# Linear attention with the joint of its batches spread over the next batch, and a mixture's change of layer with bias sums in pairs and w2 rounded on ScalarE

**Trace summary.** How to read it: one execution, slowest core, us unless ns; L and a number is a source line. 1 busy time by engine, 2 the same in 40 slices (tenths; PEclk the granted TensorE clock), 3 DMA queues, 4 the chain that set the end, 5 groups by cost and what they waited for, 6 DMA issues and landing times. The chain is left out here.

```text
span 2509.8 us, 42158 instructions
## 1 busy us (share of the span) xinstructions
PE 2187.9 (87%) x11340; PEld 1454.7 (58%) x11340; DVE 1896.6 (76%) x4319; ACT 1558.0 (62%) x3013; POOL 854.5 (34%) x748
## 2 busy tenths in 40 slices
PE   5889778777999989699989999999997588888878
PEld 3444445543333333388878877887886355656547
DVE  4778888877887788487788777768876677777756
ACT  2444322215777777578768867877886366666654
POOL 1222133340000000255565655546555233333331
PEclk8999998987999999899999999999998699999989
DMA  3000000000000000110010001000000000000001
GB/s 84 1 0 0 1 0 0 0 1 1 1 2 0 1 0 0 34 34 0 1 34 0 0 1 34 0 0 1 1 0 1 17 18 21 19 21 19 22 5 34
DMA packets 22491, 25.77 MB, mean 10 GB/s; under 512 B 4029, under 2 KB 12874, under 8 KB 22346
## 3 DMA queue, kind: packets, MB, share of 16 engines
q1 hardware_dynamic: 18314, 20.79, 3.1%
q10 hardware_dynamic: 4032, 3.38, 0.5%
HBM read 13.67 MB, written 2.10 MB: 6 GB/s over the span
## 5 line engine op out<-in xcount | busy, mean ns | idle before, releaser
L1442 ACT ACTIVATE a_probs<-a_bank 128x512 f32<-128x512 f32 (+3 forms) x1024 | 480.1, 521 | 178.2 <-PE a_bank L1257 84.4
L1963 ACT ACTIVATE moe_h<-moe_bank,moe_bias 128x512 f32<-128x512 f32 x512 | 344.7, 681 | 89.2 <-PE moe_bank L1871 88.8
L1639 DVE TENSOR_REDUCE a_maxima<-a_best_scores 128x2 f32<-128x1024 f32 x256 | 304.1, 1222 | 76.6 <-PE a_best_scores L1236 76.5
L2009 POOL TENSOR_TENSOR moe_h_lo<-moe_h,moe_h_hi 128x512 fp32r<-128x512 f32 x192 | 285.1, 1492 | 192.5 <-ACT moe_h_hi L1957 192.5
L2123 DVE TENSOR_TENSOR moe_h_lo<-moe_h,moe_h_hi 128x512 fp32r<-128x512 f32 x320 | 236.8, 757 | 144.4 <-ACT moe_h_hi L1957 144.4
L1957 ACT ACTIVATE moe_h_hi<-moe_h 128x512 fp32r<-128x512 f32 x512 | 307.4, 628 | 48.9 <-DVE moe_v L2173 48.9
L1635 DVE CUSTOM_DVE_ANT_0 a_best_scores<-a_best_scores,a_after_q 128x512 f32<-128x512 f32 (+3 forms) x512 | 240.0, 519 | 119.0 <-PE a_best_scores L1233 113.2
L1271 PE MATMUL a_bank<-a_probs,a_vaug 128*32 128x512 f32 (+3 forms) x2048 | 240.7, 543 | 9.7 <-ACT a_oT L1404 6.3
L128 POOL TENSOR_TENSOR all_ln_rstd<-all_ln_var,all_minus_half 128x4 f32<-128x4 f32 x74 | 75.8, 1025 | 458.9 <-DVE all_ln_var L117 454.5
L1869 PE MATMUL moe_bank<-moe_x_hi,moe_w_hi 128*128 128x512 f32 x512 | 212.4, 415 | 0.1
L1871 PE MATMUL moe_bank<-moe_x_hi,moe_w_lo 128*128 128x512 f32 x512 | 204.0, 399 | 0.0
(11 more groups left out here) (324 smaller groups left out, 4760.8 us busy)
## 6 DMA issues: line engine op xcount, KB each, us to landing
a_k_one<-a_k_st SPq DMA_DIRECT2D x128, 64.0 KB, 2.0
moe_w<-L_ffn_w SPq DMA_DIRECT2D x4, 1024.0 KB, 5.4
out<-all_x SPq DMA_DIRECT2D x8, 256.0 KB, 2.3
load_raw<-L_ffn_We SPq DMA_DIRECT2D x1, 512.0 KB
all_w<-L_ffn_w ACTq DMA_DIRECT2D x2, 256.0 KB
all_w_hidden<-L_attn_W_hidden ACTq DMA_DIRECT2D x1, 256.0 KB
load_raw<-L_attn_qkv_w SPq DMA_DIRECT2D x1, 192.0 KB
load_raw<-L_attn_W_qkv SPq DMA_DIRECT2D x1, 192.0 KB
```

What stands on the lines that cost most here:

```text
L1442: act.activation(probs[kt][:, h, weights(kt, rows(kt))], bank[:, rows(kt)], ACT.Exp, scale=SCALE)\
L1639: last = dve.tensor_reduce(maxima[ug % 2][:, qt, h0:h1 + 1, ROW_MAX], bank, AX_X, ALU.max)
L1963: act.activation(h[:, f, :], bank[:, :], ACT.Gelu, bias=bias[par][:, e * F + f:e * F + f + 1])\
L2009: pool.tensor_tensor(h_lo[e % 2][:, f, :], h[:, f, :], h_hi[e % 2][:, f, :].bitcast(F32), ALU.subtract)\
```

**Old kernel.**

| | before |
|---|---|
| median of 3 runs | 2513.91 us (2510.89 to 2514.34) |
| the profiled execution's own time | 2511.54 us |
| its span in the trace | 2509.8 us |
| TensorE busy | 2187.9 us (87%) |
| VectorE busy | 1896.6 us (76%) |
| ScalarE busy | 1558.0 us (62%) |
| GpSimd busy | 854.5 us (34%) |
| mean granted TensorE clock | 0.942 of full speed |

**Task.**

```python
x = x + s * g                      # after layer 0; xn = _layernorm(x)

def _L1_attn_ref(x, qkv_w, proj_w, alpha_log, beta_log):     # 8 batches of 512 rows, DIM 128, 16 heads of 8
    ...
    phi_q = jax.nn.relu(q) + EPS
    phi_k = jax.nn.relu(k) + EPS
    kv = jnp.einsum('bhnd,bhne->bhnde', phi_k, v)
    S = jnp.cumsum(kv, axis=2)
    out = jnp.einsum('bhnd,bhnde->bhne', phi_q, S)
    ...
    denom = jnp.maximum(scale * pos, EPS)
    out = out / denom
    out = out.transpose(0, 2, 1, 3).reshape(b, n, c)
    return out @ proj_w.T

def _L1_ffn_ref(x, w1, b1, w2, b2):
    h = jax.nn.gelu(jnp.einsum('bse,eh->bsh', x, w1) + b1, approximate=False)
    return jnp.einsum('bsh,he->bse', h, w2) + b2

def _moe_layer(x, rw, rb, g, b, w1, b1, w2, b2):             # layer 2: 4 of these, 4 experts, top 2, F = 512
    ...
    xe = xhat[None] * g[:, None, None, :] + b[:, None, None, :]
    h = jax.nn.gelu(jnp.einsum('ebsh,ehf->ebsf', xe, w1) + b1[:, None, None, :], approximate=False)
    y = jnp.einsum('ebsf,efh->ebsh', h, w2) + b2[:, None, None, :]
    expert_out = x[None] + y
    comb = jnp.einsum('bsk,bske->bse', vals, jax.nn.one_hot(idx, E, dtype=x.dtype))
    return jnp.einsum('bse,ebsh->bsh', comb, expert_out)
```

**Modification.** Layer 1: the loop is unrolled by kind of batch (first, middle, last). The last three sums of a batch, its division, its projection and its sum into x move into the next batch's loop over e; the work for the next batch's x, keys, values and queries moves up into the loop as well, and the first spread of values is issued a batch ahead. Values are held twice; the four PSUM banks that fed VectorE become two for spread values and one shared by y and the projection, and the gelu gets a second bank.

```diff
+        x_hi, x_lo = halves("x", [P, N])
+        v_hi, v_lo = pair("v_hi", [P, N], F32R), pair("v_lo", [P, N], F32R)
...
-        to_act, to_dve, qkv, summed = Ring(sem, "to_act", bank[0:1], F), Ring(sem, "to_dve", bank[1:5], HD + 2), \
-            Ring(sem, "qkv", bank[5:7], 4), Ring(sem, "summed", bank[7:8], 1)
+        to_act, products, spread_v, qkv, summed = Ring(sem, "to_act", bank[0:2], F), Ring(sem, "products", bank[2:3], 2), \
+            Ring(sem, "spread_v", bank[3:5], HD), Ring(sem, "qkv", bank[5:7], 4), Ring(sem, "summed", bank[7:8], 1)
...
+        def run(eng, first, body, end):
+
+            first()
+            body("first", 0, 0)
+            with eng.Fori(0, NB // 2 - 1, 1) as two:
+                body("middle", 2 * two + 1, 1)
+                body("middle", 2 * two + 2, 0)
+            body("last", NB - 1, 1)
+            end()
...
-            def body(b, par, more):
-                def add_up(e):
-                    pe.wait_ge(z_ready, b * HD + (e + 1))
-                    if e == 0:
-                        pe.wait_ge(summed.free, summed.job(b, par, 0)[1])
-                    pe.matmul(summed.banks[0][:, :], gather[:, e, :], z[e % DEEP][:, :],
-                              start=(e == 0), stop=(e == HD - 1)).then_inc(summed_step, 1)
-
-                pe.wait_ge(qkv.free, qkv.drained(b, V))
-                for e in range(HD):
-                    bank, turn = to_dve.job(b, par, VE + e)
-                    pe.wait_ge(to_dve.free, turn)
-                    pe.matmul(bank[:, :], spread_e[:, e, :], v_hi[:, :], start=True, stop=False)
-                    pe.matmul(bank[:, :], spread_e[:, e, :], v_lo[:, :], start=False, stop=True).then_inc(to_dve.full, 1)
-                    if e % 2 == 1:
-                        f = e // 2
-                        bank, turn = to_act.job(b, par, f)
-                        pe.wait_ge(to_act.free, turn)
-                        split_product(bank[:, :], w1_hi[:, f * P:(f + 1) * P], w1_lo[:, f * P:(f + 1) * P]).then_inc(to_act.full, 1)
-                    if e >= LAG:
-                        add_up(e - LAG)
-                if more:
-                    turn_x(b + 1, 1 - par)
-                add_up(HD - LAG)
-                bank, turn = to_dve.job(b, par, Y)
-                pe.wait_ge(to_dve.free, turn)
-                pe.wait_ge(to_act.free, to_act.drained(b, F - 1))
-                for t in range(T):
-                    for f in range(F):
-                        last = pe.matmul(bank[:, t * P:(t + 1) * P], hT[:, f, t * P:(t + 1) * P], k.w2[:, f, :],
-                                         start=(f == 0), stop=(f == F - 1))
-                last.then_inc(to_dve.full, 1)
-                for e in range(HD - LAG + 1, HD):
-                    add_up(e)
-                if more:
-                    project(b + 1, 1 - par)
-                bank, turn = to_dve.job(b, par, S)
+            def add_up(b, par, e):
+                pe.wait_ge(z_ready, b * HD + (e + 1))
+                if e == 0:
+                    pe.wait_ge(summed.free, summed.job(b, par, 0)[1])
+                pe.matmul(summed.banks[0][:, :], gather[:, e, :], z[e % DEEP][:, :],
+                          start=(e == 0), stop=(e == HD - 1)).then_inc(summed_step, 1)
+
+            def attend(b, par):
+                bank, turn = products.job(b, par, S)
                 pe.wait_ge(summed.free, summed.drained(b, 0))
-                pe.wait_ge(to_dve.free, turn)
+                pe.wait_ge(products.free, turn)
                 for t in range(T):
                     last = pe.matmul(bank[:, t * P:(t + 1) * P], oT[:, t * P:(t + 1) * P], k.wT[:, PROJ1, :],
                                      start=True, stop=True)
-                last.then_inc(to_dve.full, 1)
-
...
+            def spread_values(b, par, e):
+                if e == 0:
+                    pe.wait_ge(qkv.free, qkv.drained(b, V))
+                bank, turn = spread_v.job(b, par, e)
+                pe.wait_ge(spread_v.free, turn)
+                pe.matmul(bank[:, :], spread_e[:, e, :], v_hi[par][:, :], start=True, stop=False)
+                pe.matmul(bank[:, :], spread_e[:, e, :], v_lo[par][:, :], start=False, stop=True).then_inc(spread_v.full, 1)
+
+            def body(kind, b, par):
+                if kind == "first":
+                    spread_values(b, par, 0)
+                for e in range(HD):
+                    if e < HD - 1:
+                        spread_values(b, par, e + 1)
+                    if e < F:
+                        bank, turn = to_act.job(b, par, e)
+                        pe.wait_ge(to_act.free, turn)
+                        split_product(bank[:, :], w1_hi[:, e * P:(e + 1) * P], w1_lo[:, e * P:(e + 1) * P]).then_inc(to_act.full, 1)
+                    if kind != "first" and e < LAG:
+                        add_up(b - 1, 1 - par, HD - LAG + e)
+                    if kind != "first" and e == 4:
+                        attend(b - 1, 1 - par)
+                    if e >= LAG:
+                        add_up(b, par, e - LAG)
+                    if kind != "last" and e == 4:
+                        turn_x(b + 1, 1 - par)
+                    if e == 5:
+                        bank, turn = products.job(b, par, Y)
+                        pe.wait_ge(products.free, turn)
+                        pe.wait_ge(to_act.free, to_act.drained(b, F - 1))
+                        for t in range(T):
+                            for f in range(F):
+                                last = pe.matmul(bank[:, t * P:(t + 1) * P], hT[:, f, t * P:(t + 1) * P], k.w2[:, f, :],
+                                                 start=(f == 0), stop=(f == F - 1))
+                        last.then_inc(products.full, 1)
+                    if kind != "last" and e >= 6:
+                        project(b + 1, 1 - par, ((K, 1), (V, 2)) if e == 6 else ((Q, 0),))
+                    if kind != "last" and e == 7:
+                        spread_values(b + 1, 1 - par, 0)
+
+            def end():
+                for e in range(HD - LAG, HD):
+                    add_up(NB - 1, 1, e)
+                attend(NB - 1, 1)
+
+            run(pe, first, body, end)
...
-                if more:
+                if kind != "last":
                     high(qkv, b + 1, 1 - par, X, x_hi)
-                act.wait_ge(to_dve.free, to_dve.drained(b, Y))
+                    high(qkv, b + 1, 1 - par, V, v_hi[1 - par])
+                act.wait_ge(products.free, products.drained(b, Y))
                 act.activation(g[:, :, :], y[:, :, :], ACT.Silu).then_inc(g_ready, 1)
-                if more:
-                    high(qkv, b + 1, 1 - par, V, v_hi)
...
                 for e in range(HD):
-                    if more and e == 2:
+                    if kind != "last" and e == 1:
                         ln.gpsimd_rstd(pool, b + 1, k.minus_half[:, :])
...
-            def body(b, par, more):
+            def divide(b, par):
+                bank, _ = summed.job(b, par, 0)
+                dve.wait_ge(summed_step, b * HD + (HD + DEEP))
+                dve.tensor_tensor(oT[:, :], bank[:, :], r_denom[:, :], ALU.mult).then_inc(summed.free, 1)
+
+            def add_in(b, par):
+                bank, turn = products.job(b, par, S)
                 chain.begin(b)
+                dve.wait_ge(products.full, turn)
+                dve.wait_ge(g_ready, b + 1)
+                dve.tensor_tensor(sg[:, :, :], bank[:, :].rearrange("p (t o) -> p t o", o=D), g[:, :, :], ALU.mult)\
+                   .then_inc(products.free, 1)
+                dve.wait_ge(products.free, products.drained(b, S))
+                chain.link(dve.tensor_tensor(x_of(b), x_of(b), sg[:, :, :], ALU.add))
+                chain.end()
...
+            def body(kind, b, par):
+                more = kind != "last"
 
                 def product(e):
-                    bank, turn = to_dve.job(b, par, VE + e)
-                    dve.wait_ge(to_dve.full, turn)
+                    bank, turn = spread_v.job(b, par, e)
+                    dve.wait_ge(spread_v.full, turn)
                     if e == 0:
                         dve.wait_ge(qkv.free, qkv.drained(b, K))
-                    if e >= 3:
-                        dve.wait_ge(sums_ready, b * HD + (e - 2))
-                    dve.tensor_tensor(kv[e % 3][:, :], bank[:, :], phi_k[par][:, :], ALU.mult).then_inc(to_dve.free, 1)
+                    if e >= DEEP or kind != "first":
+                        dve.wait_ge(sums_ready, b * HD + (e + 1 - DEEP))
+                    dve.tensor_tensor(kv[e % DEEP][:, :], bank[:, :], phi_k[par][:, :], ALU.mult).then_inc(spread_v.free, 1)
 
                 product(0)
                 for e in range(HD):
                     if e < HD - 1:
                         product(e + 1)
-                    dve.wait_ge(to_dve.free, to_dve.drained(b, VE + e))
-                    if e >= DEEP:
-                        dve.wait_ge(z_ready, b * HD + (e - DEEP + 1))
```

(203 more changed lines are left out.)

37 lines of the change are left out of this document (20 added, 17 removed).

**After the run.** Run time went down by 1.8%.

The changed kernel takes 2466.32 us (2463.7 to 2470.01, 4 runs), the one before 2512.4 us on the same occasions. The ratio is 0.9821, with a 95% interval of 0.9802 to 0.9839; by the medians it is 46 us faster.

The account below looks back on a forecast made before the run. The prediction took VectorE to set the pace in layer 1 and TensorE to bound the mixture. Gains of 20 (waits), 6 (scans) and 4 us (mixture) sum to 30 us, so 2484 us, 2466 to 2500 in 8 cases of 10.

Parts of the forecast that it names:

- The term of the waits: Layer 1, joints of batches: VectorE's 4.1 us wait a joint shrinks to 1.3 us, 2.8 us for each of 7 joints, about 20 us.
- The wait that the prediction foresaw: Layer 1: the last spread of values stands behind y's 4.50 us of matmuls, leaving an estimated 1.3 us of wait a batch.
- The mechanism of y's wait: Layer 1: VectorE idles 24.9 us in eight batches because TensorE makes y late in 32 matmuls of 4.50 us together.
- The term of the scans: Layer 1: scans slowed beside GpSimd's product, 23 us in excess; about half would run alone, part moves elsewhere, 6 us gained.
- The mixture's term of 4 us: Mixture, changes of layer: rounding moved to ScalarE and paired bias sums may give 1.3 us at each of three changes.
- VectorE's split of w1: Mixture, change of layer: untouched by the change, named likely cause of TensorE's idle time of about 5.5 us.
- The counter-case: Layer 1: new orders put in-order engines behind late partners, 5 us a batch, giving 2520 us; slower had chance 0.03.

**Why the prediction was right in its direction and short in its size.**

**The main cause.** The kernel became 46 us faster (2512.4 to 2466.32 us) because in layer 1 VectorE, which sets the pace there, hardly stands idle any more at the joint of two batches. Between GpSimd's first and last product of layer 1 the time went from 232.2 to 189.1 us: 31.3 us less idle time of VectorE and 11.8 us less busy time. With layer 1 changed alone the kernel took 2473.32 us. The forecast was 2484 us within 2466 to 2500, a gain of 30 us. The time lies 0.3 us inside the lower edge, and its four runs go from 2463.7 to 2470.01 us; that it falls inside the range is luck.

**The term of the waits was set too small.** The prediction took 4.1 us of wait at each joint, left an estimated 1.3 us of it, and counted 7 joints: 20 us. The measured 31.3 us also come from 7 joints: the last batch has no neighbour to move its work into, and its waits went only from 4.9 to 5.3 us. The waits before y and the division were read well: 22.3 and 7.2 us at the 7 joints, and both are gone. Two things were not. The wait that the prediction foresaw, for the last spread of values behind y's matmuls, is real, but the wait before the products with the spread values grew by 3.4 us in all (2.4 to 5.8 us) and not by 1.3 us a joint, which is 9.1 us. And 4.5 us of wait before the rest of the values, which the sum left out, went too.

**The mechanism of y's wait was half right.** The prediction said that y comes late because of its 32 matmuls of 4.50 us, and that moving them between the scans fills the wait. That does fill it: with the end of the batch put back and only the next batch's work in the loop, y had no wait. But with those matmuls put back behind the loop, and the last three sums left in the next batch, y had no wait either (0.0 us). So it was not the length of the matmuls alone that made y late, but also their place in TensorE's order: they stood behind a sum that waited 2.1 us for GpSimd. Of the two halves of the change, carrying the end of a batch into the next one is worth more by itself (232.2 to 201.1 us) than moving the next batch's work up (232.2 to 216.9 us). With the end put back, VectorE waits 2.1 us a batch for the division and 1.3 us for the projection.

**The term of the scans was right in kind and low in size.** The prediction saw that a scan beside GpSimd's product takes longer, that with other work between two scans about half would run alone, and counted 6 us net. The long scans fell from 34 to 19 of 64, and the scans' durations together by 10.4 us (101.9 to 91.5). Of the part that was to move to other instructions, only the sum into x lost (0.69 to 1.17 us), 3.4 us in 7 batches; the normalisation of x gained 2.2 us (14.4 to 12.2). That makes 9.2 us net where the prediction had 6. The rest of the 11.8 us less busy time is neighbouring instructions that overlap more. With GpSimd's product cut to 8 of 512 columns all scans took about 1.21 us and layer 1 171.7 us. So it is shown that GpSimd's product is the cause, and it still costs the changed kernel 17.4 us in layer 1.

**The mixture's term of 4 us was wrong in two places that offset each other in part.** The change itself gains more: beside the changed layer 1 the mixture takes 842.7 us without it and 836.5 us with it, 6.2 us. Little of that lies in the step that splits the weights (31.7 to 31.4 us); most lies in the step with the bias sums (31.7 to 30.1 us), and which of the edits there does it was not separated. The prediction named VectorE's split of w1 as the likely cause of TensorE's idle time at a change of layer (5.5 us of the 30 us that it read). In the kernel before, 4.57 us of that idle time are one wait for VectorE. In it VectorE splits w1 for only 0.7 us more, stands idle itself for 1.61 us with nothing in the profile that it waits for, and then does the next batch's first work. What was not foreseen is that changing layer 1 makes the mixture 4.4 us slower with no instruction of the mixture changed: after the jump back of the loop over layers VectorE waits 6.8 us in this way, where before it waited 1.61 and 2.15 us. With the weights' load moved out of the way that wait is 3.85 us. That VectorE waits there for its code is borne out by the transfers in the traces: each of these waits ends 1.5 to 1.8 us after an 8 KB packet of instructions has landed. Why the new layer 1 makes it wait for a later packet is not shown. That it moved the code, so that the loop's start falls into another packet, fits all the traces; but a kernel with only the place of the code shifted was not tried, so this stays argued. The net of the mixture was 1.8 us.

**The counter-case** that the prediction gave (the last spread of values stuck behind y's matmuls for 5 us a batch, 2520 us) did not happen: in one batch of the changed kernel TensorE did those matmuls in 3.73 us, VectorE had 3.7 us of other work meanwhile, and 0.76 us of wait was left.

**What to carry to other kernels.**

At the joint of two batches, look at what stands in front of the late product in its engine's order, and not only at the product's own length: carrying the last sums of a batch into the next one took away a wait of 24.9 us that the profile put down to 32 matmuls. Count all the waits of the engine that sets the pace (its idle time in the stretch, 38.7 us here), not only the two largest, and its instructions that are slowed by a neighbour. After a change in one stage, compare the stages behind it step by step: here the mixture took 4.4 us more without an edit of its own, by a longer wait at its loop's jump back.

**What the runs showed of the hardware.**

- A scan with SBUF inputs takes 1.21 us alone and about 1.93 us beside a GpSimd product; a sum of two SBUF tiles takes 0.69 alone and 1.17 us on average beside one; 128x512 products with one operand in PSUM stay at 0.66 to 0.69 us on average in all kernels. The Trainium skill (SBUF — State Buffer, section "Who interferes with whom") says that a VectorE instruction with two SBUF inputs contends with a GpSimd instruction that reads SBUF; by that rule, the trace agrees, and the run in which GpSimd multiplies only 8 of 512 columns shows it directly. The normalisation of x, which reads one large tile of SBUF, is slowed too: 0.49 us on average for 128x128 in the changed kernel, 0.34 us in that run.
- After the loop's jump back at a change of layer VectorE stands 3.85 and 4.15 us with no releaser, 6.5 to 7.0 us with a 2 MB load of weights beside it (in the kernels with the new layer 1; before, it was 1.6 and 2.2 us, in two pieces), and at the third change, which is straight code, it has no such wait. The Trainium skill (Runtime: NRT & Kernel Launch, section "Instruction fetch mechanics") says that a taken branch out of the loaded code forces a fetch before the engine goes on; the two jumps and the straight third change agree with it, with these numbers. So do the transfers: every such wait ends 1.5 to 1.8 us after an 8 KB packet of instructions has landed, and these packets are 5.1 to 5.5 us apart beside the load and 1.5 to 2.9 us without it.
- TensorE's granted clock in layer 1 rose from 0.90 to 0.97 of full speed, and y's 32 matmuls went from 4.50 to 3.73 us in one batch of each kernel. The sum of its idle time does not set this clock: with the end of the batch put back it is 0.98, though TensorE stands idle for 44.3 us there, as in the kernel before (44.5 us).
